# Two weight blocks turned on TensorE, two normalised tiles made by ScalarE, and the stacking copies issued by Pool, in a graph-attention and expert kernel

## The chip, the cores and the metric

The kernel runs on one core of one Trainium2 chip. The metric is the device time of one execution in microseconds (us); a kernel is timed in several executions and the median is shown. The engines are TensorE (PE, matrix products and their weight loads), VectorE (DVE), ScalarE (ACT), GpSimd (POOL) and SyncE (SP). SP, ACT and POOL also issue transfers; in the profile SPq, ACTq and POOLq are their sequencers.

## What is computed

The reference, cut to what matters (weights wq, wk, wv, wiq, wik, wiv, wo are 1024 x 1024, x is 384 x 1024, fp32):

```
h = layernorm(x)
q = h @ wq.T + bq;  k = h @ wk.T + bk;  v = h @ wv.T + bv
q2 = q @ wiq.T + biq;  k2 = k @ wik.T + bik;  v2 = v @ wiv.T + biv     # 16 heads of 64
scores = q2 @ k2.T / 8 + mask(edges, edge types)                        # 16 x 384 x 384
x = x + (softmax(scores) @ v2) @ wo.T + bo
h = layernorm(x)
x = x + sum over the top 2 of 4 open experts of  weight * (silu(h @ w1) * (h @ w3)) @ w2
```

## The kernel before, in words

Every fp32 operand of a large product is split into two fp16 parts, a high and a low one, and a product is three fp16 products (high·high, high·low, low·high). The tokens stand as three tiles of 128 rows (T = 3), a row of 1024 as eight blocks of 128 (KD = 8).

**Weight units.** A weight matrix is worked in blocks of 128 rows. Such a block is a unit u = 6·it + k. SP loads it into one of six buffers `raw[k]`; `w_part` on ACT (line 1122) writes the high part with a scaled copy, `w_part` on DVE (line 1408) writes the low part; `turn` on SP (line 419) issues one transposing transfer from the two parts into `wbt[k % 3]`; TensorE multiplies from there in `product` (line 685). Units 0 to 23 are wq, wk, wv (in pairs of blocks), units 24 to 47 are wiq, wik, wiv, units 48 to 55 are wo. ACT and DVE work two units ahead of TensorE (`w_ahead`).

**Start.** x is loaded in three tiles. DVE makes the statistics, POOL the reciprocal root (`rstd_of`, line 579), DVE the normalised tile (`normed`, line 1391), TensorE turns it in eight 128 x 128 transposes (`layer_norm_turns`, line 670), ACT and DVE read the two banks of four blocks as high and low part (lines 1119 and 1406). Between these, DVE and ACT split the first weight units, whose two parts lie in tiles of k and v that are still free (`wn_first`, line 194). The product of unit 0 is made tile by tile; after its second tile TensorE turns the rows of biases (line 737), and from this DVE makes `bias` and raises `bias_ready` (line 1444). ACT waits for `bias_ready` before it begins its part of unit 2. POOL spreads the edge keys meanwhile, which TensorE turns (line 700) and DVE compares (line 1468).

**Attention.** The inner units are done in eight rounds r, each of three units (m = 0, 1, 2 for q, k, v, `inner_phase`, line 823); a round makes q2, k2 and v2 of two heads, and works the scores, the softmax and the output of the two heads of round r - 1 in six steps (`att_step`, line 767) between the pieces of its products. For the scores, high and low parts of one head's q (and k) must stand above each other in the 128 partitions. So half of each pair of tiles is moved across partitions by four small transfers of 48 KB: `stack` on SP (line 409), for q the copies at lines 415 and 417, for k the same lines again. ACT copies the other half in place (line 1200). SP waits on `y_split` (DVE) and `stack_copied` (ACT). TensorE waits for `stacked` before the first score of the next round (line 776).

**Order on SP.** One hand-written sequence: in each iteration, for k = 0 to 5, `turn(it, k)`, in some places `stacks`, then `load(k, ...)`. The stacking copies stand between the transposing transfer of one unit and the load of another:

```
                    turn(it, k)
                    if it >= 5 and k == 1:
                        stacks(it - 1, 1)
                    elif it >= 4 and k == 4:
                        stacks(it, 0)
                    if it < 3:
                        load(k, outer[k], 2 * it + 2)
```

**Mask.** In round 0 DVE reads the sums over edges and makes four partial tiles for each of the three row tiles (line 1544); POOL adds the four of each row tile to `negmask` (line 621) and raises `mask_ready`, for which DVE waits in the first three scores of round 1. TensorE waits for all of DVE's partial tiles before it begins round 1 (line 850). POOL has nothing else to do from then until the second layer norm.

Of the kernel before, what the change touches and what calls it, by code (L numbers as in the profile page):

```python
# [18 lines left out]
P = 128  # L19
# [4 lines left out]
ALU = mybir.AluOpType  # L24
ACT = mybir.ActivationFunctionType
# [11 lines left out]
def gnn_moe_kernel(nc, x_d, src_d, dst_d, etype_d, etw_d, wq, bq, wk, bk, wv, bv, wiq, biq,  # L37
# [21 lines left out]
    with ExitStack() as ctx:  # L59
        def sb(name, shape, dt=F32):  # L60
            return ctx.enter_context(nc.sbuf_tensor(name, shape, dt))

        def sem(name):
            return ctx.enter_context(nc.semaphore(name))
# [45 lines left out]
        mhalf = sb("mhalf", [P, T])  # L110
        ident = sb("ident", [P, P])
# [82 lines left out]
        wn_first = [row_flat(a) for a in (proj["k"][0], proj["k"][1], proj["v"][0])]  # L194
# [31 lines left out]
        rstd_made = sem("rstd_made")  # L226
        xn_ready = sem("xn_ready")
# [77 lines left out]
        def flat(a):  # L305
            return a[:].rearrange("p t n -> p (t n)")

# [92 lines left out]
        def _(sp):  # L400
# [8 lines left out]
            def stack(it, i, n, parts, own):  # L409


                split = (y_split, 4 * it + (2 * i + U_INNER - 16 + n))
                copied = (stack_copied, 4 * it + (2 * i - 16 + n))
                sp.wait_ge(*(split if n == 1 else copied))
                sp.dma_start(parts[1][0:DH, :], own[1][DH:P, :]).then_inc(stacked[i], 16)  # L415
                sp.wait_ge(*(copied if n == 1 else split))
                sp.dma_start(parts[0][DH:P, :], own[0][0:DH, :]).then_inc(stacked[i], 16)

            def turn(it, k):

                u = 6 * it + k
                sp.wait_ge(w_lo, u + 1)
                if u >= 3:
                    sp.wait_ge(mm_done, u - 2)
                src = wn_first[k] if u < 3 else wn[k % 3]
                sp.dma_start_transpose(wbt[k % 3][:].rearrange("p h k c -> p (h k) c"),  # L426
                                       src.rearrange("p h d -> p (h d)")).then_inc(w_landed[k % 3], 16)
# [6 lines left out]
            def stacks(it, i):  # L434

                stack(it, i, 1, q2_hi[i], (q2[i][1], q2[i][1]))
                stack(it, i, 2, k2_hi[i], k2_hi[i])

            for it in range(8):
                for k in range(6):  # L440
                    turn(it, k)
                    if it >= 5 and k == 1:
                        stacks(it - 1, 1)
                    elif it >= 4 and k == 4:
                        stacks(it, 0)
                    if it < 3:
                        load(k, outer[k], 2 * it + 2)
                    elif it < 7:
                        load(k, inner_w[k], 2 * it - 6)
                    else:  # L450
                        load(k, (wo, k), 0)
            for k in range(2):
                turn(8, k)
                if k == 1:
                    stacks(7, 1)
                load(k, (wo, 6 + k), 0)
# [104 lines left out]
        def _(pool):  # L561
# [56 lines left out]
            for t in range(T):  # L618
# [44 lines left out]
        def _(pe):  # L663
# [17 lines left out]
            def w_ready(it, k):  # L681

                pe.wait_ge(w_landed[k % 3], 32 * it + (16 * (k // 3) + 16))
# [38 lines left out]

            pe.wait_ge(edges_f_ready, 1)
# [3 lines left out]
            layer_norm_turns(0, 1)  # L727
            layer_norm_turns(0, 2)

# [377 lines left out]
        def _(act):  # L1107
# [14 lines left out]
            def w_part(it, k):  # L1122

                u = 6 * it + k
                first = isinstance(u, int) and u < 3
                act.wait_ge(raw_in[k], 16 * it + 16)
                if not first:
                    act.wait_ge(w_landed[k % 3], 32 * it + 16 * (k // 3))
                act.activation((wn_first if first else wn)[k % 3][:, 0, :], raw[k][:], ACT.Copy,  # L1129
                               scale=W_SCALE).then_inc(w_hi, 1)  # L1130
# [239 lines left out]
        def _(dve):  # L1370
# [37 lines left out]
            def w_part(it, k):  # L1408
                u = 6 * it + k
                nat = wn_first[k] if isinstance(u, int) and u < 3 else wn[k % 3]  # L1410
# [6 lines left out]

            norm1_stats(0)
            norm1_stats(1)
            normed(1, 0)  # L1420

# [18 lines left out]
            layer_norm_lo(0, 0, 2)  # L1440
            dve.tensor_copy(edge[:, 0:3, :], acc_bank[1][:, 0:192].rearrange("p (j b) -> p j b", j=3)[:, :, 0:NB]
# [497 lines left out]
```

## Time and profile before

| | us |
|---|---|
| median of 3 runs (lowest, highest) | 594.02 (591.06, 598.01) |
| the profiled execution's own time | 594.08 |
| its span in the profile | 592.3 |
| busy: PE, DVE, ACT, POOL | 531.8, 413.1, 266.7, 75.8 |

A row of the timeline gives the start, the duration, the engine, the line, the operation, output <- input, the count, and in brackets the idle time of the engine before it with what released it. A row of the chain of waits gives start, duration and what the end of the kernel hung on in that time. A row of the waits gives engine, line, what it waited for, the total in us, the number of times and the longest. "L780" is line 780 of the kernel before.

### The profile page before, as it was taken

What the parts mean: (1) busy time and instruction counts of PE and PEld (TensorE: products, weight loads), DVE (VectorE), ACT (ScalarE), POOL (GpSimd) and SP (SyncE); (2) the same over time, 40 slices, a digit from 0 to 9 for tenths busy, and PEclk for the clock granted to TensorE, in tenths of its full rate; (3) what the DMA queues carried; (4) which work ended last, traced back from release to release, by engine and by line L of the source; (5) the groups of instructions that cost most, each with busy time, mean ns of one, the idle gap of its engine ahead of it and who ended that gap; (6) DMA issues with size and microseconds to landing.
All of it is one profiled execution on the core that took longest, in us unless ns stands there. A gap on an engine that the chain in (4) does not pass through costs nothing.

```text
span 592.3 us, 11600 instructions
## 1 busy us (share of the span) xinstructions
PE 531.8 (90%) x4046; PEld 369.6 (62%) x4046; DVE 413.1 (70%) x936; ACT 266.7 (45%) x457; POOL 75.8 (13%) x84
## 2 busy tenths in 40 slices
PE   5887999999959888998998799897999999999974
PEld 5754566666635655655565456763888887788851
DVE  6689667676866667766667754896866765766785
ACT  3232222333428666766765411323455544645530
POOL 3800000000360000000000000140001010000591
PEclk8799999999979999999999979998999999999997
DMA  8897788888776876677578195268679878877822
GB/s 302 195 206 192 175 196 204 207 212 183 190 176 146 169 174 154 157 164 179 140 180 157 38 227 91 108 176 245 180 219 271 244 203 292 249 204 232 284 83 106
DMA packets 185455, 111.27 MB, mean 188 GB/s; under 512 B 127996, under 2 KB 171204, under 8 KB 185416
## 3 DMA queue, kind: packets, MB, share of 16 engines
q1 hardware_dynamic: 181920, 99.63, 67.1%
q0 software_dynamic: 2224, 8.06, 4.0%
q10 hardware_dynamic: 1272, 3.07, 1.5%
q8 instruction: 22, 0.36, 0.3%
q14 instruction: 17, 0.14, 0.1%
HBM read 73.72 MB, written 6.09 MB: 135 GB/s over the span
## 4 chain that ended last, share of the span: by engine, by line
PE 55%; DVE 13%; DMA 10%; issue 7%; SPq 5%; POOL 4%; ACT 4%; POOLq 0%; ACTq 0%; DVEq 0%
PE bank L688 24%; PE bank L1022 12%; PE bank L1036 6%; PE bank L713 4%; DMA w<-xn 4%; DVE xn L1412 3%; SPq L426 2%; DMA k<-k 2%; PE bank L667 2%; SPq L415 2%; ACT xn L1129 2%; DMA keyb<-normed_rows,tok 2%; PE bank L804 1%; PE bank L1084 1%; DMA expert_rows<-keyb 1%
## 5 line engine op out<-in xcount | busy, mean ns | idle before, releaser
L688 PE MATMUL bank<-xt_hi,w 128*128 128x384 f16 (+1 forms) x416 | 100.8, 323 | 3.5 <-DMA w<-kt_hi 2.0
L1022 PE MATMUL bank<-xn,w 128*128 128x240 f16 x800 | 101.7, 266 | 0.6 <-DVE kt_hi L1869 0.4
L1412 DVE SCALAR_TENSOR_TENSOR xn<-raw,xn 128x1024 f16<-128x1024 f32 x53 | 66.4, 1255 | 22.9 <-ACT xn L1129 22.6
L1022 PEld LDWEIGHTS bank<-xn,w 128*128 128x128 f16 x800 | 77.9, 98 | 5.8 <-DVE kt_hi L1869 0.9
L1251 ACT ACTIVATE w<-raw 128x1024 f16<-128x1024 f32 x45 | 47.1, 1053 | 50.5 <-PE bank L1022 30.6
L1655 DVE SCALAR_TENSOR_TENSOR w<-raw,w 128x1024 f16<-128x1024 f32 x45 | 54.8, 1222 | 20.7 <-ACT w L1251 20.0
L688 PE MATMUL bank<-xt_lo,w 128*128 128x384 f16 (+1 forms) x208 | 66.4, 322 | 0.0
L1129 ACT ACTIVATE xn<-raw 128x1024 f16<-128x1024 f32 x53 | 55.5, 1050 | 9.3 <-DMA w<-xn 9.3
L688 PEld LDWEIGHTS bank<-xt_hi,w 128*128 128x128 f16 x416 | 41.2, 102 | 28.7 <-DMA w<-kt_hi 2.4
L688 PE MATMUL bank<-qt_hi,w 128*128 128x384 f16 x128 | 37.7, 340 | 6.4 <-DVE keyb L1544 6.4
L1022 PE MATMUL bank<-negmask,w 128*128 128x240 f16 x160 | 42.5, 266 | 0.0
L1453 DVE TENSOR_SCALAR y<-bank,bias 128x384 f32<-128x384 f32 x32 | 19.7, 615 | 31.3 <-ACT vt_hi L1144 10.0
L1177 ACT ACTIVATE probs<-masked,negmax 128x384 f32<-128x384 f32 x48 | 29.4, 613 | 17.9 <-DVE negmax L1560 16.6
L688 PE MATMUL bank<-keyb,w 128*128 128x384 f16 x192 | 36.3, 342 | 1.2 <-DVE keyb L1406 1.2
L688 PE MATMUL bank<-vt_hi,w 128*128 128x384 f16 x128 | 35.8, 326 | 0.0
L1172 ACT ACTIVATE pt<-bank 128x384 f16<-128x384 f32 x48 | 23.2, 483 | 27.9 <-PE bank L667 27.8
L688 PE MATMUL bank<-kt_hi,w 128*128 128x384 f16 x128 | 34.8, 326 | 0.0
L621 POOL TENSOR_TENSOR negmask<-negmask,keyb 128x384 f32<-128x384 f32 x12 | 15.2, 1270 | 129.4 <-DVE keyb L1544 128.7
L582 POOL TENSOR_TENSOR rstd<-veps,mhalf 128x1 f32<-128x1 f32 x6 | 5.2, 966 | 203.2 <-DVE veps L1382 203.2
L688 PEld LDWEIGHTS bank<-xt_lo,w 128*128 128x128 f16 x208 | 21.2, 102 | 12.0 <-issue 0.7
L1560 DVE CUSTOM_DVE_ANT_0 masked<-bank,negmask 128x384 f32<-128x384 f32 x48 | 26.0, 541 | 3.5 <-PE bank L782 3.5
L1036 PE MATMUL bank<-qt_hi,vt_lo 128*128 128x512 f16 (+1 forms) x80 | 25.4, 379 | 3.2 <-DVE qt_lo L1881 3.2
(264 smaller groups left out, 1040.9 us busy)
## 6 DMA issues: line engine op xcount, KB each, us to landing
raw<-in_L_ffn_w SPq DMA_DIRECT2D x62, 512.0 KB, 4.7
raw<-in_L_gnn_wq SPq DMA_DIRECT2D x8, 512.0 KB, 4.5
raw<-in_L_gnn_wk SPq DMA_DIRECT2D x8, 512.0 KB, 4.7
raw<-in_L_gnn_wv SPq DMA_DIRECT2D x8, 512.0 KB, 4.2
raw<-in_L_gnn_wiq SPq DMA_DIRECT2D x8, 512.0 KB, 4.2
raw<-in_L_gnn_wik SPq DMA_DIRECT2D x8, 512.0 KB, 4.1
raw<-in_L_gnn_wiv SPq DMA_DIRECT2D x8, 512.0 KB, 4.1
raw<-in_L_gnn_wo SPq DMA_DIRECT2D x8, 512.0 KB, 4.0
```

The lines of the kernel that those rows point to most:

```text
L688: mm = pe.matmul(acc, w[wi][:, k, :], act[ai][:, k, :], start=(k == 0 and wi == 0 and ai == 0), stop=(k == KD - 1 and wi == 1))
L713: mm = pe.matmul(edge_bank[t][:, 0:N], oh_src[n % OH][:, P * t:P * (t + 1)], oh_dst[n % OH][:], start=False, stop=False)
L1022: mm = pe.matmul(bank[which][:, 0:CAP], w[wi][:, k, :], xe[ai][:, k, :], start=(k == 0 and wi == 0 and ai == 0), stop=(k == KD - 1 and wi ...
L1036: mm = pe.matmul(out_bank[2 * st + half][0:rows_, :], ht[j % 2][hi_][:, P * st:P * st + rows_], w[wi][:, 512 * half:512 * (half + 1)], sta ...
L1129: act.activation((wn_first if first else wn)[k % 3][:, 0, :], raw[k][:], ACT.Copy, scale=W_SCALE).then_inc(w_hi, 1)
L1172: act.activation(pt[kk % 2][0][:].rearrange("p t c -> p (t c)"), turn_bank(f"P{kk}", first, r)[:, 0:N], ACT.Copy).then_inc(t3_hi, 1)
L1177: act.activation(probs[k % 3][:], masked[k % 2][:], ACT.Exp, scale=-1.0, bias=negmax[:, k:k + 1], accum_out=rowsum[:, k:k + 1]).then_inc(p ...
L1251: act.activation(wb[b][0][:].rearrange("p k c -> p (k c)"), raw[slot][:], ACT.Copy, scale=W_SCALE).then_inc(f_hi, 1)
L1412: dve.scalar_tensor_tensor(out=nat[:, 1, :], in0=raw[k][:], scalar=W_SCALE, in1=nat[:, 0, :], op0=ALU.mult, op1=ALU.subtract).then_inc(w_l ...
L1453: dve.tensor_scalar(y, (acc or acc_bank[k % 2])[:, 0:N], scale, b, ALU.mult, ALU.add).then_inc(y_ready, 1)
L1560: dve.tensor_tensor_reduce(out=masked[k % 2][:], in0=score_bank[k % 2][:, 0:N], in1=negmask[:, k % 3, :], scale=1.0, scalar=3.0e38, op0=AL ...
L1655: dve.scalar_tensor_tensor(out=wb[b][1][:].rearrange("p k c -> p (k c)"), in0=raw[slot][:], scalar=W_SCALE, in1=wb[b][0][:].rearrange("p k ...
```

## The change

Start: units 0 and 1 are no longer split by rows and turned by a transfer. TensorE turns the fp32 blocks from `raw[0]` and `raw[1]` into banks 0 and 1 (`weight_turns`), ACT writes the high parts from the banks straight into the weight buffer in two halves (`w_turned_hi`), DVE the low parts (`w_turned_lo`), and TensorE waits for `w_lo` in place of a landed transfer. TensorE's order becomes: layer norm tile 0, weight block 0, layer norm tile 1, edges, layer norm tile 2, weight block 1. The normalised tiles 1 and 2 are made by ACT (`shifted`), from a small factor `shift` = -mean·rstd that DVE makes (`shift_of`); DVE's statistics of tile 2 move ahead of its work on the edges. The counts on which ACT and TensorE wait for landed transfers are lowered by the two that are gone (`turned`).

Attention: the four stacking copies of a round leave SP's sequence and are issued by POOL, with the same waits. In round 0 they stand between POOL's additions for the mask.

The diff, cut to its core:

```diff
             def turn(it, k):
 
                 u = 6 * it + k
                 sp.wait_ge(w_lo, u + 1)
+                if u < 2:
+                    return
...
-                    if it >= 5 and k == 1:
-                        stacks(it - 1, 1)
-                    elif it >= 4 and k == 4:
-                        stacks(it, 0)
...
+            def stack_q(r):
+
+                i = r % 2
+                pool.wait_ge(y_split, 2 * r + U_INNER + 1)
+                pool.dma_start(q2_hi[i][1][0:DH, :], q2[i][1][DH:P, :]).then_inc(stacked[i], 16)
+                pool.wait_ge(stack_copied, 2 * r + 1)
+                pool.dma_start(q2_hi[i][0][DH:P, :], q2[i][1][0:DH, :]).then_inc(stacked[i], 16)
+
+            def stack_k(r):
+
+                i = r % 2
+                pool.wait_ge(stack_copied, 2 * r + 2)
+                pool.dma_start(k2_hi[i][1][0:DH, :], k2_hi[i][1][DH:P, :]).then_inc(stacked[i], 16)
+                pool.wait_ge(y_split, 2 * r + U_INNER + 2)
+                pool.dma_start(k2_hi[i][0][DH:P, :], k2_hi[i][0][0:DH, :]).then_inc(stacked[i], 16)
+
+            add_types(0)
+            stack_q(0)
+            add_types(1)
+            stack_k(0)
+            add_types(2)
+            for r in range(1, KD):
+                stack_q(r)
+                stack_k(r)
...
-                pe.wait_ge(w_landed[k % 3], 32 * it + (16 * (k // 3) + 16))
+                if isinstance(it, int) and it == 0 and k < 2:
+                    pe.wait_ge(w_lo, k + 1)
+                else:
+                    pe.wait_ge(w_landed[k % 3], 32 * it + 16 * turned(k))
...
+            def weight_turns(u):
+
+                pe.wait_ge(raw_in[u], 16)
+                if u == 1:
+                    pe.wait_ge(w_lo, 1)
+                for half in range(2):
+                    for j in range(4):
+                        k = 4 * half + j
+                        mm = pe.transpose(bank[half][:, P * j:P * (j + 1)], raw[u][:, P * k:P * (k + 1)], ident[:])
+                    mm.then_inc(w_turned, 1)
+
+            weight_turns(0)
+            layer_norm_turns(0, 1)
             pe.wait_ge(edges_f_ready, 1)
...
-            layer_norm_turns(0, 1)
             layer_norm_turns(0, 2)
+            weight_turns(1)
...
+            def w_turned_hi(u):
+
+                for half in range(2):
+                    act.wait_ge(w_turned, 2 * u + half + 1)
+                    ins = act.activation(wb[u][0][:, 4 * half:4 * half + 4, :],
+                                         bank[half][:].rearrange("p (k c) -> p k c", k=4), ACT.Copy, scale=W_SCALE)
+                    ins.then_inc(w_half if half == 0 else w_hi, 1)
+
+            def shifted(t):
+
+                act.wait_ge(shift_ready, t)
+                act.activation(xn[:, t, :], x[:, t, :], ACT.Identity, bias=shift[:, t:t + 1],
+                               scale=rstd[:, t:t + 1]).then_inc(xn_ready, 1)
...
-            w_part(0, 0)
             layer_norm_hi(0, 0)
-            w_part(0, 1)
+            shifted(1)
+            w_turned_hi(0)
+            shifted(2)
             layer_norm_hi(0, 1)
             layer_norm_hi(0, 2)
+            w_turned_hi(1)
...
             norm1_stats(0)
             norm1_stats(1)
             normed(1, 0)
+            norm1_stats(2)
+            shift_of(1)
...
-            norm1_stats(2)
-            normed(1, 1)
-            w_part(0, 0)
+            shift_of(2)
             layer_norm_lo(0, 0, 0)
-            normed(1, 2)
-            w_part(0, 1)
+            w_turned_lo(0)
             layer_norm_lo(0, 0, 1)
...
             layer_norm_lo(0, 0, 2)
+            w_turned_lo(1)
```

## Rows read from the trace of the kernel before

**Rows 1.** The page, chain that ended last: share of the span by engine.
```profile
PE 55%; DVE 13%; DMA 10%; issue 7%; SPq 5%; POOL 4%; ACT 4%; POOLq 0%; ACTq 0%; DVEq 0%
```

**Rows 2.** The waits, 180 to 320 us: total us, times, longest us.
```profile
PE bank L780 <- DMA k<-k: 5.8, 6, 1.5
```

**Rows 3.** The chain of waits, one round of attention: start us, us, what.
```profile
228.99 1.88 SPq L426
...
230.91 1.05 SPq L415
...
232.66 0.60 SPq L415
...
233.30 1.91 DMA k<-k
```

**Rows 4.** The timeline of the same round.
```profile
227.43 0.52 ACT L1200 ACTIVATE k_stack<-k 64x384 f16<-64x384 f16 x1
...
234.15 0.33 PE L688 MATMUL bank<-qt_hi,w 128*128 128x384 f16 x1
...
235.33 0.33 PE L780 MATMUL bank<-k,q 128*128 128x384 f16 x1 [0.86 <-DMA k<-k]
...
235.96 0.17 DVE L1559 RECIPROCAL rinv<-rowsum 128x1 f32<-128x1 f32 x1 [0.43 <-PE bank L782]
```

**Rows 5.** The chain of waits at the start.
```profile
18.89 4.60 PE bank L688 x48
...
26.42 1.73 SPq L426
...
41.34 3.90 PE bank L688 x24
```

**Rows 6.** Stretches of the start: length, busy us by engine (count), granted clock, DMA share, GB/s.
```profile
12.00:16.00 4.00, 2.84 (x13) 2.44 (x13) 4.00 (x6) 2.58 (x5) 1.64 (x5) 0.50 1.08 400
...
22.00:23.00 1.00, 1.00 (x16) 1.00 (x14) 0.00 (x0) 0.00 (x0) 1.00 (x3) 0.71 1.05 238
```

**Rows 7.** The timeline of the start.
```profile
9.85 0.66 PE L725 MATMUL bank<-ident,edges_f 48*128 48x48 f32 x4
...
10.64 1.06 ACT L1129 ACTIVATE kt_hi<-raw 128x1024 f16<-128x1024 f32 x1 [3.75 <-DMA raw<-in_L_gnn_wq]
...
11.60 1.06 ACT L1119 ACTIVATE xt_hi<-bank 128x512 f16<-128x512 f32 x2
...
11.80 1.97 PE L678 MATMUL bank<-ident,xn 128*128 128x128 f32 x8 [1.29 <-DVE xn L1394]
...
12.87 1.28 DVE L1406 TENSOR_TENSOR xt_lo<-bank,xt_hi 128x512 f16<-128x512 f32 x2
...
23.72 0.22 DVE L1444 COPY bias<-bank 128x56 f32<-128x56 f32 x1 [4.99 <-PE bank L737]
...
28.87 1.04 PE L700 MATMUL bank<-ident,keyb 128*128 128x128 f32 x8
```

**Rows 8.** Line 635, POOL's gathers of 512 KB: duration of the issue in ns, and landing.
```profile
L635 POOL DMA_INDIRECT keyb<-normed_rows,tok x10: 920/1150/1432, 394.1 to 486.0; - x10
...
DMA to landing us min/median/max: 4.4/7.5/10.9
```

**Rows 9.** The timeline of POOL, the first two additions for the mask.
```profile
157.01 5.29 POOL L621 TENSOR_TENSOR negmask<-negmask,keyb 128x384 f32<-128x384 f32 x4 [126.14 <-DVE keyb L1544]
163.58 5.52 POOL L621 TENSOR_TENSOR negmask<-negmask,keyb 128x384 f32<-128x384 f32 x4 [1.28 <-DVE keyb L1544]
```

**Rows 10.** The chain of waits in round 1.
```profile
174.06 0.32 PE bank L780
...
181.69 0.55 DVE masked L1560
```

**Rows 11.** The timeline where POOL issues beside VectorE's work.
```profile
445.20 1.15 POOL L635 DMA_INDIRECT keyb<-normed_rows,tok  x1 [29.21 <-PE bank L1006]
...
446.06 1.23 DVE L1881 SCALAR_TENSOR_TENSOR qt_lo<-raw,qt_hi 128x1024 f16<-128x1024 f32 x1 [0.54 <-ACT qt_hi L1346]
```

More of the change, by code:

```diff
@@ L110, in gnn_moe_kernel @@
         mhalf = sb("mhalf", [P, T])
+        shift = sb("shift", [P, T])
         ident = sb("ident", [P, P])
@@ L306, in flat, with turned @@
             return a[:].rearrange("p t n -> p (t n)")
+        def turned(k):
+            return k // 3 + (1 if k % 3 == 2 else 0)
         keys_per_unit = [0, 2, 2, 2, 3, 3]
@@ L407, in _ @@
                 sp.dma_start(raw[k][:], rows(w)[i]).then_inc(raw_in[k], 16)
[L409 to L417, printed above, removed]
             def turn(it, k):
@@ L615, in _, with add_types @@
             pool.tensor_scalar(diag_w[:], ident[:], 2.0 ** (30 - 127), None, ALU.mult).then_inc(consts, 1)
-            for t in range(T):
+            def add_types(t):
                 pool.wait_ge(types_ready, t + 1)
@@ L1124, in w_part @@
                 u = 6 * it + k
-                first = isinstance(u, int) and u < 3
                 act.wait_ge(raw_in[k], 16 * it + 16)
[L1127 to L1130, printed above, removed]
+                if not (isinstance(u, int) and u < 5):
+                    act.wait_ge(w_landed[k % 3], 32 * it + 16 * (turned(k) - 1))
+                nat = wn_first if isinstance(u, int) and u == 2 else wn[k % 3]
+                act.activation(nat[:, 0, :], raw[k][:], ACT.Copy, scale=W_SCALE).then_inc(w_hi, 1)
+            def w_turned_hi(u):
[8 more added lines that the diff above has]
+                               scale=rstd[:, t:t + 1]).then_inc(xn_ready, 1)
             def w_ahead(it, k):
                 w_part(it if k < 4 else it + 1, (k + 2) % 6)
-            w_part(0, 0)
             layer_norm_hi(0, 0)
-            w_part(0, 1)
+            shifted(1)
+            w_turned_hi(0)
+            shifted(2)
             layer_norm_hi(0, 1)
             layer_norm_hi(0, 2)
+            w_turned_hi(1)
             def y_part(it, k, n, b, dst, count, scale):
@@ L1409, in w_part @@
                 u = 6 * it + k
-                nat = wn_first[k] if isinstance(u, int) and u < 3 else wn[k % 3]
+                nat = wn_first if isinstance(u, int) and u == 2 else wn[k % 3]
                 dve.wait_ge(w_hi, u + 1)
@@ L1416, in w_ahead, with shift_of, w_turned_lo @@
                 w_part(it if k < 4 else it + 1, (k + 2) % 6)
+            def shift_of(t):
+                dve.wait_ge(rstd_made, t + 1)
+                dve.scalar_tensor_tensor(out=shift[:, t:t + 1], in0=mv[:, t, 0:1], scalar=-1.0, in1=rstd[:, t:t + 1],
+                                         op0=ALU.mult, op1=ALU.mult).then_inc(shift_ready, 1)
+            def w_turned_lo(u):
+                for half in range(2):
+                    dve.wait_ge(*((w_half, u + 1) if half == 0 else (w_hi, u + 1)))
+                    part = slice(4 * half, 4 * half + 4)
+                    ins = dve.scalar_tensor_tensor(out=wb[u][1][:, part, :],
+                                                   in0=bank[half][:].rearrange("p (k c) -> p k c", k=4),
+                                                   scalar=W_SCALE, in1=wb[u][0][:, part, :],
+                                                   op0=ALU.mult, op1=ALU.subtract)
+                ins.then_inc(w_lo, 1)
             norm1_stats(0)
```

12 lines of the change are left out of this document (5 added, 7 removed).

## The prediction

> **What bounds the kernel now.** I read the chain of waits of the page first: TensorE carries 55% of it, but transfers hold 10% and SP's issuing 5% [rows 1]. So a twentieth of the time the end hangs on SP taking its turn, and the change touches SP's sequence in two places: the start and the rounds of attention. Each is read from its own stretch.
>
> In a round of attention the chain runs over SP: a transposing transfer is issued in 1.88 us, then the four stacking copies at 1.05 us and three times some 0.60 us, and the last of them lands 1.91 us after its issue at 233.30 [rows 3]. Only then can TensorE make the first score: it has stood idle for 0.86 us at 235.33 [rows 4]. This wait for the copy of k occurs six times between 180 and 320 us, 5.8 us in total, 0.97 us each [rows 2]. So the long chain over SP is worth only 0.97 us a round: without it TensorE would have come to that score some 0.9 us earlier by its own work.
>
> At the start the chain is: product of unit 0 from 18.89 on, 48 matrix products in 4.60 us [rows 5], the rows of biases read by DVE at 23.72 [rows 7], then unit 2 split and handed to SP at 26.42 [rows 5]. The granted clock is 0.50 from 12 to 16 us and 0.71 in the microsecond from 22 to 23 [rows 6]: TensorE had paused several times, was at its lower level (1.2 GHz), and came to the higher one (2.4 GHz) only in the middle of unit 0.
>
> **The change part by part.** *Start.* TensorE's own order is the longest path I find, so I add it up. `raw[0]` has landed at 10.64, when ACT could begin with it; eight fp32 turns at the lower clock take 1.97 us [rows 7]. So weight block 0 is turned at 12.61, the second layer norm tile (eight more) at 14.58, the edges (0.66 us) at 15.24. From 10.64 TensorE has run without a gap; in the kernel before it went on without one from 18.89 and was faster by 23. I therefore take the third layer norm tile and weight block 1 at the higher clock, 1.04 us for eight [rows 7]: 17.32. Then unit 0 begins, 1.6 us earlier than now, and at the higher clock: 24 products of full width take 3.90 us [rows 5], so two of three tiles take 2.60 us, up to 19.92. With 0.25 us for turning the biases, estimated from eight turns in 1.04 us and the hand-over, DVE reads them at 20.2 instead of 23.72: 3.5 us earlier.
>
> What feeds this is not late. ACT makes tile 1 while weight block 0 is turned: two half reads (1.06 us) and one pass of about 1.06 us [rows 7] after the first tile's turn bring it to about 11.6, before TensorE wants it at 12.61. Behind ACT's waits stand its reads of weight block 0, and behind these tile 2, done by about 14.3 and wanted at 15.24. Unit 0's low part is done by about 14.2 (two DVE passes of 0.64 us each). Unit 1's is done about 1.6 us after its turn, 18.9, and TensorE begins unit 1 at 21.5; this cover of 2.6 us gone, each microsecond would count. Two transposing transfers and two fp16 passes of ACT and DVE leave the stretch; the loads behind them on SP are issued earlier, and nobody waits for these.
>
> What follows the biases hangs on them link by link: ACT's part of unit 2, DVE's, SP's transfer at 26.42, and unit 3 behind it. All of it moves by 3.5 us, and up to round 0 TensorE and DVE only hand the work to and fro, so I carry it to the end. Bounds: nothing gained, if the clock stays low to the first product; 5.4 us, if unit 0 could begin without weight block 1 and at the higher clock (1.04 us for that block and half of the 1.97 us twice).
>
> *Rounds 2 to 7.* The copies no longer stand behind SP's transposing transfer. In the round shown ACT ends its copy of k at 227.95 (227.43 and 0.52), DVE's part is there already. Without the wait TensorE would want the data at 235.33 less 0.86, 234.47 [rows 4]. No plain copy issued by POOL is in the trace. The nearest rows are POOL's gathers: 1.15 us to issue one, 4.4 to 10.9 us to landing, 7.5 in the median, for 512 KB [rows 8]; and SP's copies of the same 48 KB, 1.91 us [rows 3]. Two issues of 1.15 us with an estimated 0.3 us between put the second at about 229.4. It lands at 231.3 by SP's copy, at 233.8 by the quickest gather, and at 236.9 by the median gather. I take the first two: the size is that of SP's copies, a tenth of a gather. So the data is there and the wait goes: 5.8 us. The next wait is close by: DVE waited 0.43 us for this very score [rows 4], so DVE comes forward by only half of the shift, but TensorE's next pieces are products that don't need DVE, and I find no reader that stalls. Dearest, the copies come 1.6 us later than now and cost 6 x 1.6 = 9.6 us.
>
> The Trainium skill speaks against this gain: "DMA: Bandwidth & Descriptors", section "Issuing engines are not separate DMA queues", says that issuing from several engines saves only the sequencer's time to initiate, usually small beside the transfer. Here the trace disagrees about small: SP's issuing before the landing takes over 4 us against 1.91 us of transfer [rows 3]. By the rule this part would be worth nothing and the kernel would take 591.4 us.
>
> *DVE beside POOL's issuing.* A pass of 1024 columns beside a gather's issue took 1.23 us [rows 11], about the 1.28 us that two of half that width take [rows 7]. I cost it at nothing.
>
> *Round 1.* Here POOL still adds for the mask, 5.29 and 5.52 us for the first two row tiles [rows 9]. The copies of q come after the first, at 162.30, and hold the second back from 163.58 to about 164.9; it ends at 170.4, and the second copy of k is issued at about 171.9. With 1.9 to 4.4 us it lands at 173.8 to 176.3. TensorE wants it at 174.06 [rows 10], so the cost is 0 to 2.2 us. I take 0.8, nearer SP's copies; with the median gather it would be 5.3. The third addition ends near 178, and DVE's third score, its reader, begins at 181.69 [rows 10]: hidden by over 3 us.
>
> *Sum.* The profiled execution took 594.08 us, span 592.3 and 1.78 around it; the median of the runs is 594.02, so nothing is corrected. 594.08 - 3.5 - 5.8 + 0.8 = 585.6 us.
>
> **The rivals.**
>
> *The clock stays low at the start.* Then the last 16 turns take 3.94 us in place of 2.08, unit 0 begins at 19.2 and runs as slowly as now, and the start is worth nothing: 594.08 - 5.8 + 0.8 = 589.1. For it: before, the clock stayed low through 24 turns of the same kind with pauses between [rows 6, 7]. Against it: the new order leaves no pause after 10.64.
>
> *The wait in the rounds is only handed on.* Another chain, DVE's most likely, ends just before the copies do, and the rounds keep their length: 594.08 - 3.5 + 0.8 = 591.4. For it: DVE's 0.43 us is only half of the shift. Against it: six waits that name the copy, and TensorE's products behind it that depend on nothing else.
>
> *POOL's copies land late (the other side).* If they take what the median gather takes, 7.5 us from issue, they come 1.6 us later than now in six rounds and 5.3 us late in round 1: 594.08 - 3.5 + 9.6 + 5.3 = 605.5, slower. It decides from a landing of about 5.1 us after the second issue on (234.47 less 229.4), and is a loss on the sum from about 5.8 us (then 0 in the rounds and 3.6 in round 1 against the 3.5 of the start). For it: all POOL transfers in the trace are that slow. Against it: they move ten times as much and read from memory, not from SBUF. In a sentence of its own: the Trainium skill, "SBUF — State Buffer", section "SBUF: two separate sides", warns that descriptors of such a transfer can't be written while VectorE runs in a two-port mode; the pass beside the gather that rows 11 show doesn't decide this, as its operation is another one.
>
> **How the numbers follow.** The forecast has 0.60, the low clock 0.17, the handed-on wait 0.14, the late landing 0.09. About 1% (5.9 us) is what a measurement of this kernel can tell from no change: the border is 588.1. Of the forecast's own cases nine tenths lie below it, of the low clock's and the handed-on wait's about a quarter each, which makes 0.61 faster; slower takes the greater part of the late landing, 0.05; the rest, 0.34, is the same. The range begins at 582.0, where the start gives 5.4 us and round 1 costs nothing (582.9), with a little for what else moves, and ends at 592.5, above the two middle rivals; only the late landing and extremes are left out.
>
> **What the profile would show.** Right: unit 0's first product near 17.3 us with a granted clock near 1 from 15 us on, DVE's read of the biases near 20.2, SP's first transposing transfer near 23; no wait of TensorE for the copy of k in rounds 2 to 7, and a round of about 19.6 us in place of 20.6. Wrong: the clock at 0.50 until 19 us; POOL's copies landing over 5 us after issue; rounds of the old length with another releaser before the first score; DVE's passes longer beside POOL's issues.

## The result and the profile after

| | before | after |
|---|---|---|
| median of 4 runs each (lowest, highest), us | 593.5 (591.06, 598.01) | 584.85 (582.96, 586.42) |
| ratio, 95% interval | | 0.985 (0.9806 to 0.9893) |
| the profiled execution's own time, us | 594.08 | 586.42 |
| its span, us | 592.3 | 584.7 |

The time fell by 8.65 us in the medians and 7.7 in the profiled executions, where 8.5 was forecast. How it comes about is best read by setting the same events of several timelines beside each other. "Shift" is the time against the kernel before; the last four columns are kernels of the section on experiments, as shifts too. Each column is one profiled execution; those of after, start_only, copies_only and copies_first_on_sp were the slowest of their kernel.

| event (us) | before | after | shift | start_only | copies_only | copies_first_on_sp | busy_before |
|---|---|---|---|---|---|---|---|
| first product of unit 0 | 18.89 | 16.63 | -2.26 | -2.31 | -0.12 | -0.04 | -0.78 |
| DVE reads the biases | 23.72 | 19.71 | -4.01 | -4.07 | -0.52 | +0.15 | -2.52 |
| first score of round 1 | 173.85 | 170.07 | -3.78 | -3.84 | -0.06 | +4.56 | -2.05 |
| first score of round 2 | 194.16 | 188.49 | -5.67 | -3.76 | -2.14 | +2.53 | -1.84 |
| first score of round 7 | 297.07 | 286.16 | -10.91 | -3.97 | -7.33 | -2.67 | -0.12 |
| first gather of tokens | 394.15 | 386.72 | -7.43 | -1.33 | -4.55 | +0.03 | +1.03 |
| end of the span's work | 589.83 | 582.21 | -7.62 | -1.16 | -4.58 | -0.04 | +0.50 |

The kernel after gains 3.8 us in the start, keeps them to round 1, gains 7.1 more in the rounds, and loses 3.3 again behind round 7. Three stretches, three readings.

**The start.** The chain of waits of the kernel after, from 2 to 31 us (start, duration, what), answers to [rows 5]:

```profile
2.19 8.37 DMA raw<-in_L_gnn_wq
...
10.61 1.97 PE bank L748 x8
12.57 1.71 PE bank L692 x8
14.28 0.59 PE bank L755 x4
14.87 1.05 PE bank L692 x8
15.92 0.87 PE bank L748 x8
16.79 2.68 PE bank L705 x48
...
22.51 4.38 DMA w<-vt_hi
...
26.93 4.07 PE bank L705 x24
```

And the windows over the same time (window, then the busy times of PE, its weight loads, DVE, ACT and POOL, then granted clock, DMA share and GB/s), beside [rows 6]:

```profile
12.00:14.00 2.00, 2.00 (x11) 1.85 (x9) 1.66 (x3) 2.00 (x4) 0.00 (x0) 0.50 1.03 422
14.00:16.00 2.00, 2.00 (x17) 1.70 (x16) 1.14 (x2) 1.79 (x4) 0.00 (x0) 0.78 1.04 397
16.00:18.00 2.00, 2.00 (x33) 1.99 (x32) 2.00 (x6) 1.58 (x4) 1.67 (x3) 1.00 0.54 207
```

The chain is TensorE's own order from the landing of `raw[0]` on, without a gap, as the prediction had it. The clock comes to its higher level between 14 and 16 us, before unit 0 begins at 16.63, so unit 0's 48 products take 2.68 us and not 4.60. The first transposing transfer begins at 22.51.

**A round.** The timeline of the round that answers to [rows 4], cut to the copies and what stands beside them (start, duration, engine, line, operation, in brackets the idle time before):

```profile
220.69 0.52 ACT L1246 ACTIVATE k_stack<-k 64x384 f16<-64x384 f16 x1
...
220.99 1.22 DVE L1458 SCALAR_TENSOR_TENSOR xn<-raw,xn 128x1024 f16<-128x1024 f32 x1
...
221.50 0.52 POOL L627 DMA_DIRECT2D k_stack<-k_stack  x1 [5.55 <-ACT k_stack L1246]
...
222.01 0.53 POOL L629 DMA_DIRECT2D k<-k  x1
222.13 0.55 DVE L1452 TENSOR_TENSOR keyb<-bank,keyb 128x384 f32 x1
222.24 1.81 SPq L425 DMA_TRANSPOSE w<-xn  x1
...
226.21 0.54 PE L681 MATMUL bank<-ident,yv 128*128 128x128 f32 x3 [0.38 <-ACT yv L1241]
227.56 0.33 PE L810 MATMUL bank<-k,q 128*128 128x384 f16 x1
```

The issues of transfers from 220 to 226 us (KB each, median us from issue to landing):

```profile
k_stack<-k_stack POOLq DMA_DIRECT2D x1, 48.0 KB, 1.8
k<-k POOLq DMA_DIRECT2D x1, 48.0 KB, 1.9
w<-xn SPq DMA_TRANSPOSE x1, 4.3
```

TensorE's waits from 180 to 320 us (for what, total, times, longest), against [rows 2]:

```profile
PE bank L834 <- DVE pt L1452: 4.5, 11, 0.6
PE bank L681 <- ACT yv L1241: 2.2, 6, 0.4
PE bank L681 <- DMA w<-xn: 1.4, 1, 1.4
```

POOL issues the copies as soon as ACT has made its half, 0.74 us before SP comes to its transposing transfer. They have landed at 223.9, 3.7 us before the first score at 227.56. That score has no bracket: TensorE comes to it straight from its products, and no row of the waits names the copy. The round takes 19.53 us in place of 20.6.

**Behind round 7.** TensorE waits for the transposing transfer of unit 49 in both kernels. First before, then after:

```profile
315.74 0.52 PE L667 MATMUL bank<-ident,yv 128*128 128x128 f32 x3 [1.35 <-DMA w<-xn]
316.09 1.14 PE L688 MATMUL bank<-keyb,w 128*128 128x384 f16 x6
```

```profile
304.87 0.74 PE L681 MATMUL bank<-ident,yv 128*128 128x128 f32 x3 [1.39 <-DMA w<-xn]
305.40 2.13 PE L705 MATMUL bank<-keyb,w 128*128 128x384 f16 x6
```

The wait is the same, 1.35 and 1.39 us. But behind it the six products take 1.14 us before and 2.13 after. The windows show the clock. Before, it stays at 1.00 from 314 to 320:

```profile
316.00:318.00 2.00, 1.93 (x16) 1.21 (x15) 1.88 (x4) 0.54 (x2) 0.00 (x0) 1.00 0.57 156
```

After, it is

```profile
306.00:308.00 2.00, 2.00 (x8) 1.03 (x7) 0.87 (x2) 0.13 (x1) 0.00 (x0) 0.50 0.27 53
...
330.00:332.00 2.00, 2.00 (x7) 0.75 (x5) 1.52 (x5) 0.00 (x0) 0.00 (x0) 0.50 1.31 247
...
340.00:342.00 2.00, 2.00 (x7) 0.88 (x6) 1.82 (x5) 0.00 (x0) 0.00 (x0) 0.50 1.22 249
...
370.00:372.00 2.00, 2.00 (x31) 2.00 (x29) 2.00 (x4) 0.38 (x1) 0.00 (x0) 0.50 0.03 8
```

at its lower level (1.2 GHz) four times, each time behind a pause of TensorE of 1.4 to 2.1 us (1.39 before 304.87, 2.12 before 329.30, 1.98 before 337.79, 1.72 before 368.58). The kernel before shows only one such stretch here, around 340 to 347 us.

### The profile page after: what moved, and what is told of

Read it like the earlier page. It is cut to its first block, busy times and chain, and to the rows that moved or that the text cites. A ratio compares the mean times of both kernels' runs of the same rounds, so it can differ in the third digit from the quotient of the medians.

```text
span 584.7 us, 11641 instructions
## 1 busy us (share of the span) xinstructions
PE 534.1 (91%) x4062; PEld 373.4 (64%) x4062; DVE 411.4 (70%) x938; ACT 269.8 (46%) x461; POOL 94.7 (16%) x116
## 4 chain that ended last, share of the span: by engine, by line
PE 60%; DVE 13%; issue 7%; ACT 7%; DMA 6%; POOL 5%; ACTq 0%; POOLq 0%; DVEq 0%; SPq 0%
PE bank L705 27%; PE bank L1052 12%; PE bank L1066 6%; PE bank L730 4%; PE bank L681 3%; ACT xn L1159 3%; DVE xn L1458 2%; PE bank L834 2%; DMA keyb<-normed_rows,tok 2%; DMA w<-xn 2%; DMA raw<-in_L_gnn_wq 1%; DVE same L1531 1%; PE bank L1114 1%; DVE pt L1452 1%; PE bank L1036 1%
## 5 line engine op out<-in xcount | busy, mean ns | idle before, releaser
L705 PE MATMUL bank<-xt_hi,w 128*128 128x384 f16 (+1 forms) x416 | 98.9, 317 | 1.3 <-DMA w<-vt_hi 1.0
L705 PE MATMUL bank<-xt_lo,w 128*128 128x384 f16 (+1 forms) x208 | 64.7, 317 | 0.0
L705 PEld LDWEIGHTS bank<-xt_hi,w 128*128 128x128 f16 x416 | 40.0, 99 | 26.1 <-DMA w<-vt_hi 1.3
L705 PE MATMUL bank<-keyb,w 128*128 128x384 f16 x192 | 37.7, 350 | 1.2 <-DVE keyb L1452 1.2
L1066 PE MATMUL bank<-qt_hi,vt_lo 128*128 128x512 f16 (+1 forms) x80 | 26.6, 394 | 2.7 <-DVE qt_lo L1944 2.7
L705 PEld LDWEIGHTS bank<-keyb,w 128*128 128x128 f16 x192 | 19.4, 104 | 13.8 <-issue 3.1
L705 PEld LDWEIGHTS bank<-xt_lo,w 128*128 128x128 f16 x208 | 20.6, 99 | 12.0 <-issue 0.5
```

The costliest lines, as they stand in the source:

```text
L705: mm = pe.matmul(acc, w[wi][:, k, :], act[ai][:, k, :], start=(k == 0 and wi == 0 and ai == 0), stop=(k == KD - 1 and wi == 1))
L1066: mm = pe.matmul(out_bank[2 * st + half][0:rows_, :], ht[j % 2][hi_][:, P * st:P * st + rows_], w[wi][:, 512 * half:512 * (half + 1)], sta ...
```

## The experiments

**Halves of the change.** *start_only* takes the start of the kernel after and leaves the copies on SP; *copies_only* takes the copies on POOL and leaves the start. The cores of the two edits, against the kernel before:

```diff
+            weight_turns(0)
             layer_norm_turns(0, 1)
...
             layer_norm_turns(0, 2)
+            weight_turns(1)
```

```diff
-                    if it >= 5 and k == 1:
-                        stacks(it - 1, 1)
...
+            for r in range(1, KD):
+                stack_q(r)
+                stack_k(r)
```

> Only the start is changed, the copies stay with SP. My reading (start and copies are two separate gains): TensorE begins unit 2 about 3.8 us earlier than in the kernel before (26.9 in place of 30.7), reaches the round-1 score 3.8 us earlier, and the six waits for the copy of k are all still there, about 5.8 us. Time 2 to 4 us below the kernel before, ratio 0.993 to 0.997. Rival (the start's gain is used up before the end, because later stretches have fixed times): unit 2 begins earlier, but the time is within 1 us of the kernel before. If the rounds also shorten here, the copies are not the cause of that.

> Only the copies move to POOL, the start is as before. My reading: round 1 costs nothing (0 us, the forecast had 0.8), the rounds shrink from 20.6 to 19.5 us, about 7 us in all by 310 us, and unit 2 begins at 30.7 as before. Time 4 to 7 us below the kernel before, ratio 0.988 to 0.993. Rival (POOL's copies gain only the 5.8 us that the waits name, and round 1 costs 0.8): 5 us by 310 us. If the sum of start_only and copies_only differs from the full change by more than 2 us, the two are not separate.

Measured: start_only 588.97 us median, ratio 0.9899 (0.9866 to 0.9932); copies_only 585.91, ratio 0.9846 (0.9797 to 0.9895). Both gained more than was expected of them (2 to 4 and 4 to 7 us). start_only has its six waits for the copy of k still, 6.0 us in all; copies_only has none. Up to round 7 the halves add up in the profiles: -3.97 and -7.33 against -10.91 of the whole. To the end they don't add: the medians stand 5.2 and 8.3 us below the kernel before of the same series (594.18), their sum is 13.5, and the whole change gave 8.65. By the bound of 2 us that was set before, the halves are not separate over the whole kernel. In the profiles both lose 2.8 us between round 7 and the end, and the whole change 3.3; that accounts for the profiles, but why the medians of the halves stand so low no run shows.

**Who issues, or where in the order.** *copies_first_on_sp* is the kernel before with one thing changed: SP issues the copies ahead of the transposing transfer of the same step, no longer behind it.

```diff
-                    turn(it, k)
                     if it >= 5 and k == 1:
                         stacks(it - 1, 1)
                     elif it >= 4 and k == 4:
                         stacks(it, 0)
+                    turn(it, k)
```

> The kernel before with SP still issuing the copies, but ahead of the transposing transfer that they stood behind; nothing else changed. If the place in SP's sequence made the wait (my reading), the copies of k land some 2 us earlier, the six waits at the first score go, and the rounds shrink to about 19.5 us like with POOL: the time as copies_only within 2 us. If the issuer matters (SP's 0.6 us for each issue now delays the transposing transfer, and the product that waits for that comes late), the rounds stay above 20 us and TensorE waits for the transposed weights instead: ratio over 0.995.

Measured: 589.56 us median, ratio 0.989 (0.9832 to 0.9949). SP's part of a round (timeline):

```profile
227.14 0.47 SPq L415 DMA_DIRECT2D q_stack<-q  x1
227.66 0.59 SPq L417 DMA_DIRECT2D q<-q  x1
229.48 0.46 SPq L415 DMA_DIRECT2D k_stack<-k_stack  x1
229.98 0.60 SPq L417 DMA_DIRECT2D k<-k  x1
230.68 1.34 SPq L426 DMA_TRANSPOSE w<-xn  x1
```

The waits for the copies are gone here too, and from round 1 to round 7 the kernel gains 7.2 us, like the two with POOL. So the place in SP's sequence made the wait, and not the issuer. The time missed what was expected, however: it was to lie within 2 us of copies_only, and the median is 3.7 us above. The profile shows where this execution lost more. Up to the biases its start is that of the kernel before, but it comes to round 1 4.56 us late, and the clock shows why:

```profile
33.00:35.00 2.00, 2.00 (x9) 0.97 (x7) 1.28 (x2) 0.00 (x0) 0.00 (x0) 0.54 1.22 285
```

Unit 2's transposing transfer had been issued about a microsecond late (27.50), since DVE's split of it took 2.20 us in place of 1.24. TensorE paused for 1.97 us, came to unit 2 1.28 us late (32.02 for 30.74), and made it at the lower level; a second such stretch followed at 50 to 53 us. This execution took 594.01 us, the fastest of the four 585.92. Why two of the other three stayed near 589.5 is not shown.

**The clock at the start, alone.** *busy_before* is the kernel before with 25 more turns of the identity between its three layer norm tiles and unit 0 (`keep(n)` is n turns of `ident` into a bank that is free).

```diff
+            keep(6)
             layer_norm_turns(0, 1)
+            keep(5)
             layer_norm_turns(0, 2)
+            keep(14)
```

> The kernel before with 25 extra turns of the unit matrix into a free bank, put where TensorE waited between the layer norm tiles and before unit 0; nothing else changed. It asks how much of the 3.8 us of the start is the clock alone. My reading: the clock rises before unit 0, the product's first 48 take about 2.7 us in place of 4.6, DVE reads the biases at about 21.8 in place of 23.7, so 1.9 us of the 3.8; the other half is the data being there earlier. Rival (all of it is the transposing transfer's latency): biases still at 23.7, or the extra turns only delay unit 0. The time falls by 1 to 2 us at most, within the noise of three rounds.

Measured: 594.36 us median, ratio 0.9966 (0.9928 to 1.0004). The windows show the clock rising before unit 0:

```profile
14.00:16.00 2.00, 1.98 (x10) 1.58 (x9) 2.00 (x4) 0.44 (x1) 0.00 (x0) 0.50 1.06 358
16.00:18.00 2.00, 2.00 (x19) 1.84 (x17) 2.00 (x5) 1.15 (x2) 0.65 (x2) 0.97 1.22 227
18.00:20.00 2.00, 1.97 (x35) 1.89 (x35) 0.69 (x2) 0.00 (x0) 2.00 (x4) 1.00 0.86 269
```

The first score of round 1 comes 2.05 us earlier, but not all of this is the clock: unit 0 begins 0.78 us earlier already, with the first transposing transfer issued in 3.15 us in place of 3.88. From unit 0's first product to DVE's read of the biases it is 3.09 us in place of 4.83, and 3.08 in the kernel after. So the clock is worth 1.7 us of the start's gain, a little under half, and the earlier data the rest. The gain does not reach the end: in round 2 TensorE waits 2.18 us for the copy of k, the clock falls behind that wait, and by round 3 the shift is -0.14.

```profile
192.32 0.33 PE L787 MATMUL bank<-k,q 128*128 128x384 f16 x1 [2.18 <-DMA k<-k]
```

```profile
194.00:196.00 2.00, 2.00 (x8) 0.88 (x6) 0.27 (x1) 0.33 (x2) 0.00 (x0) 0.50 1.21 275
```

**Who makes the normalised tiles.** *norm_dve* is the kernel after with tiles 1 and 2 made by DVE again.

```diff
-            shifted(1)
...
-            shifted(2)
...
-            shift_of(1)
+            normed(1, 1)
...
-            shift_of(2)
+            normed(1, 2)
```

> The kernel after, with normalised tiles 1 and 2 made by DVE again (the line that makes tile 0) in place of ACT. Theory (the start's gain comes from the weight blocks that no longer pass through splits and a transfer, and from the clock; ACT's normalising only keeps DVE free): DVE reads the biases 0 to 0.5 us later than the kernel after does at the same clock, and the time is within 0.3% of the kernel after. Rival (tiles 1 and 2 by ACT are what lets TensorE run without a pause, so that without them the clock stays low): biases 2 us later or more, and half of the start's gain gone.

Measured: 583.01 us median, ratio 0.9816 (0.9747 to 0.9885); biases at 20.04, 0.33 us later than after. The median is 0.3% below that of the kernel after, in another series, and the intervals of the two ratios overlap. The theory holds: this part of the change is worth nothing that can be measured.

**How much the copies have in hand.** *pause2* and *pause5* are the kernel after with linked memsets on POOL (2.17 and 5.52 us) in front of the copies of k.

```diff
                 pool.wait_ge(stack_copied, 2 * r + 2)
+                if r > 0:
+                    for _ in range(5):
+                        link(pool.memset(diag_col[:], 0.0))
```

> The kernel after, with two linked memsets (together some 2.2 us) on POOL in front of the copies of k in rounds 1 to 7, so that these copies start about 2.2 us later and nothing else changes. Theory (the gain of the rounds is that the copies land some 3.5 us before TensorE wants them, so the issuing engine or the exact moment does not matter): rounds stay 19.5 us long, the time is that of the kernel after within 0.3%, and no wait of TensorE for the copies appears. Rival (the copies are only just in time, and the gain depends on POOL being quick): six waits of about 2 us, time 10 to 14 us longer, at or above the kernel before.

> As pause2 with five linked memsets (some 5.5 us). Theory (a slack of some 3.5 us): TensorE waits some 2 us for the copies in each of the rounds 2 to 7, rounds of 21.3 to 22 us, and the time is 10 to 17 us longer than the kernel after, slower than the kernel before by some 3 to 9 us. Rival (copies that land late are absorbed by the other work of the round, as DVE's chain sets its length): less than 3 us in all. Rival (the copies were just in time): some 5 us in each of six rounds, 30 us.

Measured: pause2 584.94 us median, ratio 0.9838 (0.9793 to 0.9882); pause5 596.84, ratio 1.0032 (1.0 to 1.0064). The waits of TensorE from 180 to 325 us, first of pause2, then of pause5:

```profile
PE bank L813 <- DMA k<-k: 2.1, 3, 1.6
```

```profile
PE bank L813 <- DMA k<-k: 11.6, 6, 2.8
```

With the longer pause, 12 us are lost against the kernel after, and the six waits hold 11.6 of them: the gain hangs on the landing, and lateness is not absorbed. With the shorter one the time is that of the kernel after. But three waits are there, which a slack of 3.7 us had excluded. The issues from 182 to 189 us show the reason:

```profile
k_stack<-k_stack POOLq DMA_DIRECT2D x1, 48.0 KB, 3.4
k<-k POOLq DMA_DIRECT2D x1, 48.0 KB, 4.3
w<-xn SPq DMA_TRANSPOSE x2, 5.2
```

Issued 2.5 us later, behind the transposing transfer and the load, the copies need 3.4 and 4.3 us in place of 1.8. So what they have in hand is not a fixed time: it shrinks where they are issued beside SP's transfers. (In pause5, issued later still, they land in 2.2 and 2.1 us in that round.)

**Where the 3.3 us behind round 7 went.** *kept_late* is the kernel after with turns of the identity in the waits that a fall of the clock followed; *kept_all* has them also in the waits for the keys (41 to 52 us, not in the diff) and for the mask before round 1 (its first lines).

```diff
             inner_phase(0, 4, 0, True, False, False)
+            keep(48)
             pe.wait_ge(types_ready, T)
...
             w_ready(8, 0)
+            pe.wait_ge(masked_max, 41)
+            keep(10, score_bank[0])
             w_ready(8, 1)
...
+            keep(9)
             pe.wait_ge(t3_split, C_OUT)
...
+                    keep((0, 16, 5, 15, 0, 0, 0, 0)[r])
                     out_turn(r - 1)
...
+                if t == 2:
+                    keep(13)
                 layer_norm_turns(C_LN2, t)
```

> The kernel after, with short turns of the identity put into those waits of TensorE behind round 7 that a lower granted clock followed (before the transposing transfer of unit 49, around the first three output turns, before the last layer norm tile). Nothing that the kernel needs is changed. Theory (the 3.3 us that the kernel after lost again behind round 7 are the clock's): the granted clock there stays at 1.00, the shift against the kernel before is about -11 us from round 8 to the gather in place of -7.4, and the time is 2.5 to 4.5 us shorter than the kernel after (580 to 582.5). Rival (the loss comes from transfers or from DVE, which come late there anyway): same clock at 1.00, but a shift at the gather that stays near -7.4 and a time within 1 us of the kernel after.

> As kept_late, and also turns of the identity in the key waits between 41 and 52 us and in the wait of 6.4 us before round 1 (both are followed by a granted clock of 0.50 in the kernel before and after alike). Theory (the clock after a long wait is a loss of its own, here some 1.9 and 2.6 us): first score of round 1 some 4.5 us earlier than in the kernel after, and the time 3.5 to 4.5 us shorter than kept_late (576 to 579). Rival (those stretches hang on DVE and on transfers): no more than 1 us shorter than kept_late.

Measured: kept_late 581.88 us median, ratio 0.9782 (0.9748 to 0.9815); kept_all 580.33, ratio 0.9736 (0.9699 to 0.9772). In the same series pause2, as fast as the kernel after, has 584.94. The same place in the windows of kept_late:

```profile
302.00:304.00 2.00, 2.00 (x23) 1.49 (x21) 2.00 (x6) 0.80 (x3) 0.00 (x0) 1.00 0.09 21
304.00:306.00 2.00, 2.00 (x23) 1.45 (x22) 1.52 (x7) 1.19 (x5) 0.00 (x0) 1.00 0.95 268
```

From round 7 to the end the shift of kept_late goes from -14.45 to -14.70, that of kept_all from -12.79 to -12.67: nothing is given back, and the granted clock is at 1.00 from round 8 to the gather. So the 3 us go with the clock. That the profiles have other shifts to begin with comes from the start: kept_late's clock stayed at 1.00 through the whole start and the key waits (biases at 18.36), without any turn added there; kept_all's fell at 10 us (biases at 20.66). Against kept_late, kept_all is 1.5 us shorter, where 3.5 to 4.5 were expected. The clock stayed at 1.00 in both stretches, but other waits took part of the place. One of them is in its timeline and names the copies:

```profile
169.09 0.32 PE L817 MATMUL bank<-k,q 128*128 128x384 f16 x1 [0.93 <-DMA k<-k]
```

**Round 1.** *order_only* is the kernel after, *kept_order* is kept_all, each with POOL's copies of k of round 1 ahead of its second addition for the mask.

```diff
             stack_q(0)
-            add_types(1)
             stack_k(0)
+            add_types(1)
             add_types(2)
```

> The kernel after, with POOL's copies of k of round 1 in front of its second addition for the mask, nothing else. Theory (in the kernel after these copies, issued behind the addition, land before TensorE wants them only because TensorE runs at its lower level after the wait of 6.4 us): no change, within 0.3% of the kernel after, first score of round 1 where it was. Rival (they are on the path there too): round 1 earlier by 0.5 to 1 us.

> kept_all with the same change of order. Theory (with the clock kept up TensorE waits 0.93 us for these copies in round 1, which is the cost that the prediction had for that round): no wait there, about 0.9 us shorter than kept_all (579 to 580). Rival (another wait of that length takes its place, since DVE's mask comes then): within 0.3 us of kept_all.

Measured: order_only 585.01 us median, ratio 0.9851 (0.9786 to 0.9916); kept_order 578.4, ratio 0.9742 (0.9698 to 0.9787). In kept_order POOL issues the second copy of k at 158.57, and the first score of round 1 follows without a bracket:

```profile
158.57 0.52 POOL L629 DMA_DIRECT2D k<-k  x1 [0.70 <-DVE k_lo L1688]
```

```profile
166.02 0.33 PE L817 MATMUL bank<-k,q 128*128 128x384 f16 x1
```

From the first product of round 1 (164.22; 166.19 in kept_all) to that score, kept_order takes 1.80 us and kept_all 2.90, as expected; in order_only nothing changes beyond noise. In the whole time this step can't be told from noise: the median is 1.9 us below that of kept_all, but in another series, and the ratios to the kernel before are alike. kept_order beats both kernels: its median is 6.6 us below order_only in the same series and 6.4 below the kernel after in another, and its ratio's interval doesn't overlap that of the kernel after.

**Keeping the clock at the start.** *kept_start* is kept_order with 24 more turns of the identity between 1.6 and 14 us.

```diff
-        WARM_UP = 24
+        WARM_UP = 34
...
+            keep(6, acc_bank[0])
             weight_turns(0)
+            keep(4, acc_bank[0])
             layer_norm_turns(0, 1)
...
+            keep(4, acc_bank[0])
             layer_norm_turns(0, 2)
```

> kept_order with turns of the identity in the start as well: ten more at the beginning, six before weight block 0, four before each of layer norm tiles 1 and 2. Theory (what differs between executions at the start is whether the clock falls while TensorE waits for the first tile and the first weight block): granted clock 1.00 from 3 us on, biases near 18.4 us in every profile, and a median 0 to 1.5 us below kept_order (578 to 580) with runs closer together. Rival (these turns stand in the way of the work they should cover): 0.5 to 1.5 us longer than kept_order.

Measured: 581.89 us median, ratio 0.9801 (0.9755 to 0.9847): 3.5 us longer than kept_order in the same series, more than either case had expected. The start did what the theory said (clock 1.00 from 3 us on, biases at 18.46), and until the gather of tokens kept_start stands with kept_order (shifts -15.94 and -16.36). Then its profile loses some 5.5 us in one place. TensorE's timeline of kept_start, and then of kept_order:

```profile
391.15 0.51 PE L1053 MATMUL bank<-ident,keyb 128*128 128x128 f32 x3 [3.77 <-issue]
396.16 1.25 PE L1053 MATMUL bank<-ident,keyb 112*128 112x112 f32 x5 [4.49 <-issue]
```

```profile
391.49 1.83 PE L1050 MATMUL bank<-ident,keyb 128*128 128x128 f32 x8 [4.52 <-issue]
```

"issue" means that TensorE waited for nothing that the profile shows. All kernels have one such stop here (4.2 us before, 4.8 after), kept_start has two, the second in the middle of a group of eight turns. What TensorE waits for there, and whether the added instructions moved the second stop to this place, no run tried; it stays open. The list of queues for 391 to 397 us has one packet of a queue called "instruction", but so has that of pause2 for 182 to 189 us, where there is no such stop, so it decides nothing.

## Why the prediction was right, and where it was not

**The start, -3.5: right, a little small.** Unit 0 began at 16.63 for 17.32, the biases were read at 19.71 for 20.2, and 3.8 us reached round 1. The term that was mis-sized is the length of the groups of eight turns. The prediction added their shown durations (1.97 us); from the start of one group to the next it is 1.76 (10.61 to 12.37 in the timeline), because the shown end lies behind the moment from which the next can start. All the steps together make the 0.69 us. The rival that the clock stays low fell: in all nine profiles with this start and no turns added to it (after, start_only, pause2, pause5, norm_dve, order_only, kept_late, kept_all, kept_order) the clock was up before unit 0. But it fell and rose at other moments in most of them, so the biases were read anywhere from 18.36 to 20.66, a gain of 3.1 to 5.4 us, with the forecast near its lower end. The upper bound of 5.4 us doesn't follow from the two terms given for it: 1.04 and 1.97 on top of 3.5 make 6.5. The earliest read, in kept_late with the clock never down, was 5.36 us ahead of the kernel before.

**The rounds, -5.8: the mechanism right, the size 7.1.** The same reading failed here. The waits of [rows 2] count idle time from the modelled end of the last product. In [rows 4] that product starts at 234.15; products follow each other every 0.16 us there, so without the wait the score would have started at 234.31 and not at 234.47. That makes 1.02 us a round for the 0.86 shown, and 1.03 to 1.07 was measured from each round to the next from round 2 on. From round 1 to round 2, where the wait was 1.47, it was 1.89; some 0.25 of this comes before the second score of round 1, where the clock rose sooner (2.70 us from the first score for 2.95). Rows of starts would have given 5.8 + 6 x 0.16 = 6.8.

**Handed on, or landed late: both fell.** No other releaser took the place of the copy (the waits after), and the copies of k took 1.8 to 2.0 us from issue, about as SP's had (in one round 2.2 and 2.6), not a gather's 4.4 to 10.9; issuing one took 0.52 us, not 1.15. pause5 shows that the price named for late copies is real: past the slack each microsecond counts, six times.

Of the Trainium skill, "DMA: Bandwidth & Descriptors", section "Issuing engines are not separate DMA queues", the runs bear out the half that another issuer by itself saves little: copies_first_on_sp gains 7.2 us without one. They don't bear out that the time to initiate is small beside the transfer: what SP did ahead of the landing was 4 us of issuing, and getting out from behind it was the gain. The 591.4 us that the prediction had by that rule did not come.

Of the Trainium skill, "SBUF — State Buffer", section "SBUF: two separate sides", the warning about descriptors behind a busy VectorE does not show in this round: DVE works through both issues (220.99 to 222.68), and they take 0.52 and 0.53 us and land in 1.8 and 1.9. DVE's pass of 1024 columns took 1.22 us beside them, no longer than in rows 7 and 11, so costing it at nothing held. Whether its passes were of the kind that the page means, the rows don't tell.

**Round 1, +0.8: measured, no wait.** The kernel after reaches the score as early as start_only, whose copies stay with SP (-3.78 and -3.84). Two steps of the term were too dear: POOL's two issues of q took 1.39 us in all where 2.6 were priced, and the hold on the second addition was nothing, as they went into a gap that POOL had anyway. The landing, 3.2 us from issue, lay within the bounds. The last copy was there about 0.9 us before the score. (Before, the score begins at 173.85; the 174.06 of the term is where a piece of the chain begins.) kept_all shows that this rests on TensorE running at its lower level behind the wait for the mask: kept up, it waits 0.93 us for the copies.

**"I carry it to the end": the step that failed.** Nothing was priced behind round 7. There the profiled execution gave back 3.3 us, and kept_late, whose clock stayed up, gave back nothing. The profiles without added turns behind round 7 say the same. With three or four falls of the clock between round 7 and the gather, the loss to the end was 2.6 to 3.3 us (after, start_only, copies_only, copies_first_on_sp, order_only). With one or two it was -0.3 to 0.6 (norm_dve, busy_before, pause2). pause5 had two falls and lost 2.2 us, 1.2 of them in the round right behind. So the loss depends on the execution, and the profiled one of after was the slowest of its four. The forecast of 585.6 thus owes its closeness in part to luck, two errors of opposite sign: 10.9 us gained where 8.5 were forecast, and some of it lost where nothing was.

## What to carry to other kernels

Price a wait of TensorE from start to start: the idle time of a row begins at a modelled end and is short by what the pipeline overlaps, here 0.16 us in each round. Where a small transfer lands late, look first at what stands ahead of it in its issuer's sequence; a change of place can be worth as much as another issuer. And a gain that shortens one stretch moves every later wait: look at the granted clock behind its waits, and try a few idle turns in them. Here that gave some 4.5 us more than the change alone (kept_all), and kept_start shows that such turns can also cost.

## What was not expected of the hardware

The same wait of 1.4 us was followed by a granted clock of 1.00 in one execution and of 0.50 in another, and a microsecond of lateness ahead of a fall grew to several (copies_first_on_sp: 1.3 us late at unit 2, 4.6 us at round 1). POOL's copies of 48 KB landed in 1.8 to 2.6 us in the rounds of the kernel after, and in 3.2 to 4.3 us when pause2 issued them beside SP's transfers. And with 24 more short instructions at the start the kernel took 3.5 us longer in the median; in the profile the loss came some 375 us later, at a stop of TensorE that names no releaser.
